# Adding the last product onto `out` in DRAM by a GpSimd DMA, instead of loading a partial sum and adding it on VectorE

## What was changed

Stage A stores its tiles straight into `out` instead of `acc_dram`. In the last stage the 16 loads are gone; ScalarE writes the scaled product into one of the two output buffers, and GpSimd issues a DMA that adds this buffer onto the tile of `out` in DRAM. The `acc_loaded` semaphores and the `accb` buffers go. GpSimd issues the addition of tile t-3 after it has scaled back tile t, and the last three at the end; ScalarE takes the result of tile t-2 after its other work of tile t, and waits for the addition of t-4, counted by `b_st`, before it writes that buffer again.

```diff
 # SyncE
-                sp.dma_start(acc_dram[bass.ds(t, 1)]..., tile_of(x_raw, t)).then_inc(a_st, 16)
+                sp.dma_start(out_rows[bass.ds(t, 1)]..., tile_of(x_raw, t)).then_inc(a_st, 16)
...
-            def load(t, p):
-                sp.dma_start(accb[p], acc_dram[bass.ds(t, 1)]...).then_inc(b_ld[p], 16)
-            def store(t, p):
-                sp.wait_ge(b_out, t + 1)
-                sp.dma_start(out_rows[bass.ds(t, 1)]..., outb[p]).then_inc(b_st[p], 16)
...
 # GpSimd
+            def add(t):
+                pool.wait_ge(b_out, t + 1)
+                g.dma_start(out_rows[t], outb[t % 2], accum_op=ALU.add).then_inc(b_st[t % 2], 16)
+
+            pool.wait_ge(a_st, 16 * NT)
             for t in range(NT):
                 h_scaled_back(t)
+                if t >= 3:
+                    add(t - 3)
+            for t in range(NT - 3, NT):
+                add(t)
 # VectorE
-            def result(t):
-                p = t % 2
-                v.wait_ge(b_ld[p], 16 * (t // 2 + 1))
-                if t >= 2:
-                    v.wait_ge(b_st[p], 16 * (t // 2))
-                v.wait_ge(b_mm, t + 1)
-                V.scalar_tensor_tensor(out=outb[p], in0=ps[:, p, :], scalar=sdh, in1=accb[p], op0=ALU.mult,
-                                       op1=ALU.add).then_inc(b_out, 1)
 # ScalarE
+            def result(t):
+                p = t % 2
+                if t >= 2:
+                    act.wait_ge(b_st[p], 16 * (t // 2))
+                act.wait_ge(b_mm, t + 1)
+                A.activation(outb[p], ps[:, p, :], ACT.Copy, scale=sdh).then_inc(b_out, 1)
...
             for t in range(NT):
                 b_highs(t)
                 if t + 2 < NT:
                     b_kept(t + 2)
                     b_magic(t + 2)
+                if t >= 2:
+                    result(t - 2)
+            result(NT - 2)
+            result(NT - 1)
```

More of the change, by code:

```diff
@@ L146, in ffn_kernel @@
         ht = RX[:, 0:2 * FP].bitcast(F16).rearrange("p (b s f) -> p b s f", b=2, s=2)
-        accb = [RX[:, 2 * FP + p * D:2 * FP + (p + 1) * D] for p in range(2)]
         outb = [RX[:, 2 * FP + (2 + p) * D:2 * FP + (3 + p) * D] for p in range(2)]
@@ L218, in ffn_kernel @@
         b_mm, b_out = sem("down_product"), sem("out_ready")
-        b_ld = [sem(f"acc_loaded{p}") for p in range(2)]
-        b_st = [sem(f"out_stored{p}") for p in range(2)]
+        b_st = [sem(f"out_added{p}") for p in range(2)]
         class Quant:
@@ L315, in store_acc @@
                 sp.wait_ge(a_acc, t + 1)
-                sp.dma_start(acc_dram[bass.ds(t, 1)].rearrange("a p d -> p (a d)"), tile_of(x_raw, t)).then_inc(a_st, 16)
+                sp.dma_start(out_rows[bass.ds(t, 1)].rearrange("a p d -> p (a d)"), tile_of(x_raw, t)).then_inc(a_st, 16)
             for f in range(FT):
@@ L324, in _ @@
                 store_acc(t)
-            sp.wait_ge(a_st, 16 * NT)
-            sp.wait_ge(h_mm, 3 * NT)
-            def load(t, p):
-                sp.dma_start(accb[p], acc_dram[bass.ds(t, 1)].rearrange("a p d -> p (a d)")).then_inc(b_ld[p], 16)
-            def store(t, p):
-                sp.wait_ge(b_out, t + 1)
[L334 to L343, removed]
             for p in range(2):
@@ L1242, in _ @@
                     b_scaled(t + 2)
-                if t >= 2:
-                    result(t - 2)
             b_lows(NT - 1)
-            result(NT - 2)
-            result(NT - 1)
         @block.scalar
```

## The program it belongs to

```python
xn = _layernorm(x)                                   # x: (2, 1024, 512) f32, 2048 rows of 512
attn = einsum('bsk,nk->bsn', xn, w_attn * block_mask)
xq, wg, wu = (nvfp4_qdq(v[:, up_reorder_index], 128) for v in (xn, w_gate, w_up))
h  = silu(xq @ wg.T) * (xq @ wu.T)                   # 2048 x 1376
hq = nvfp4_qdq(h[:, down_reorder_index], 128)
wd = nvfp4_qdq(w_down[:, down_reorder_index], 128)
ffn = hq @ wd.T * mlp_output_scale + xn @ lr_A @ lr_B
out = x + attn + ffn
```

## Baseline

| | before |
|---|---|
| median of 3 runs | 567.11 us |
| the profiled execution's own time | 564.84 us |
| its span | 563.0 us |
| TensorE busy | 498.4 us (89%) |
| VectorE busy | 433.8 us (77%) |
| ScalarE busy | 198.4 us (35%) |
| GpSimd busy | 120.6 us (21%) |
| chain of waits, whole span | PE 73%, DVE 13%, DMA 4%, ACT 3% |
| granted TensorE clock, mean | 0.972 |

### Its profile

The page is one execution under the profiler, slowest core; times in us unless marked ns, Lnnn a source line. Parts: engine busy times, 40 slices in busy tenths (PEclk is TensorE's granted clock), DMA queues, the critical chain, the costliest instruction groups (busy, mean ns, idle before and its releaser), DMA issues.

```text
span 563.0 us, 8313 instructions
## 1 busy us (share of the span) xinstructions
PE 498.4 (89%) x2734; PEld 283.9 (50%) x2734; DVE 433.8 (77%) x779; ACT 198.4 (35%) x360; POOL 120.6 (21%) x118
## 2 busy tenths in 40 slices
PE   5557469997999999999999989999717999999997
PEld 2335445554555555445444446666514555555553
DVE  2889948878778887755767347878799999999951
ACT  2665434332544444422231103232332442442320
POOL 6720252350222212270000000000013313313310
PEclk9999789999999999999999999999957999999999
DMA  8994789983010000060000000000100221221221
GB/s 264 387 385 163 253 261 363 383 300 145 19 39 20 20 0 0 1 189 17 0 0 0 0 0 2 1 1 0 39 0 0 76 63 50 75 72 40 75 75 38
DMA packets 28232, 53.67 MB, mean 95 GB/s; under 512 B 5456, under 2 KB 10576, under 8 KB 28208
## 3 DMA queue, kind: packets, MB, share of 16 engines
q1 hardware_dynamic: 22816, 34.75, 17.5%
q0 software_dynamic: 5392, 18.62, 10.0%
HBM read 32.19 MB, written 21.17 MB: 95 GB/s over the span
## 4 chain that ended last, share of the span: by engine, by line
PE 73%; DVE 13%; DMA 4%; ACT 3%; issue 3%; POOL 2%; SPq 1%; DVEq 0%; ACTq 0%; POOLq 0%
PE ps L463 20%; PE ps L465 20%; PE ps L464 20%; PE ps L454 11%; DMA RH<-in_L_attn_data_dram 2%; DVE RX L844 1%; DVE amx L840 1%; DMA gate_up_turned_dram<-RH 1%; DVE RW L814 1%; DMA RH<-gate_up_turned_dram,uix 1%; PE ps L560 1%; DVE RH L1021 1%; POOL RH L374 1%; ACT RH L1385 1%; DVE RW L748 1%
## 5 line engine op out<-in xcount | busy, mean ns | idle before, releaser
L463 PE MATMUL ps<-RW,RX 128*128 128x512 f16 (+1 forms) x448 | 161.8, 361 | 0.3 <-DVE RH L1021 0.3
L464 PE MATMUL ps<-RW,RX 128*128 128x512 f16 (+1 forms) x448 | 161.6, 361 | 0.0
L465 PE MATMUL ps<-RW,RX 128*128 128x512 f16 (+1 forms) x448 | 161.5, 361 | 0.0
L454 PE MATMUL ps<-ident,RW 128*128 128x128 f32 x300 | 49.2, 318 | 31.6 <-POOL RW L410 13.1
L1021 DVE SCALAR_TENSOR_TENSOR RH<-ps,sc,RH 128x512 f32 (+2 forms) x48 | 32.7, 681 | 48.9 <-ACT RH L1385 48.9
L463 PE MATMUL ps<-RD,RX 128*128 128x512 f16 x176 | 67.0, 380 | 0.0
L464 PE MATMUL ps<-RD,RX 128*128 128x512 f16 x176 | 67.0, 380 | 0.0
L465 PE MATMUL ps<-RD,RX 128*128 128x512 f16 x176 | 66.9, 380 | 0.0
L465 PEld LDWEIGHTS ps<-RW,RX 128*128 128x128 f16 (+1 forms) x448 | 43.9, 98 | 44.7 <-issue 0.6
L1385 ACT ACTIVATE RH<-ps,sc 128x512 f32 (+2 forms) x48 | 30.7, 641 | 98.6 <-PE ps L465 98.6
L463 PEld LDWEIGHTS ps<-RW,RX 128*128 128x128 f16 (+1 forms) x448 | 43.9, 98 | 41.2 <-DVE RH L1021 1.0
(11 more groups left out here) (141 smaller groups left out, 714.4 us busy)
## 6 DMA issues: line engine op xcount, KB each, us to landing
RH<-in_L_attn_data_dram SPq DMA_DIRECT2D x8, 512.0 KB, 10.2
x_turned_dram<-RX SPq DMA_DIRECT2D x16, 256.0 KB, 4.6
gate_up_turned_dram<-RH SPq DMA_DIRECT2D x4, 1024.0 KB, 6.0
acc_dram<-RH SPq DMA_DIRECT2D x16, 256.0 KB, 4.2
RX<-acc_dram SPq DMA_DIRECT2D x16, 256.0 KB, 2.7
out_dram<-RX SPq DMA_DIRECT2D x16, 256.0 KB, 2.0
RD<-in_L_ffn_w_down_dram SPq DMA_DIRECT2D x1, 2752.0 KB, 16.7
gate_up_turned_dram<-RH SPq DMA_DIRECT2D x2, 768.0 KB, 8.1
```

The costliest lines, as they stand in the source:

```text
L454: return nc.tensor.transpose(dst, src, ident[:, :])
L463: nc.tensor.matmul(dst, lh, rh, start=first, stop=False)
L464: nc.tensor.matmul(dst, lh, rl, start=False, stop=False)
L465: return nc.tensor.matmul(dst, ll, rh, start=False, stop=last)
```

## Timing with the edit

Change in run time: +1.0%.

| | before | after |
|---|---|---|
| median | 566.96 us (4 runs, 562.88 to 567.15) | 571.54 us (4 runs, 570.12 to 572.64) |
| the profiled execution's own time | 564.84 us | 570.12 us |
| its span | 563.0 us | 568.2 us |
| start of the last matmul to end of span | 3.74 us | 8.95 us |

The kernel became slower: the ratio is 1.0105, with a 95% interval of 1.0075 to 1.0135. By the medians that is 4.6 us, by the two profiled executions 5.3 us. The fourth row of the table is worked out from the timelines: the last matmul starts at 559.26 us before and at 559.25 us after, so all of the 5.2 us by which the spans differ lies behind TensorE's work.

The account below looks back on a forecast made before the run. The prediction took TensorE to bound the last stage once filled, leaving only the tail to change: 567.1 - 0.1 (shorter copy) + (4.6 - 2.0) (later landing) = 569.6 us, range 567.7 to 572.0.

Parts of the forecast that it names:

- TensorE bounds the stage, so what VectorE is relieved of buys nothing: Last stage from 430 us: TensorE is busy all of every window, so relieving VectorE gains nothing until the last matmul.
- No new stall in the steady part, since the additions have time to land: Last stage, steady part: each addition has most of one tile's 8.3 us to land before its buffer is wanted.
- The last transfer takes 4.6 us to land instead of 2.0 us, and that is all that the tail gains: Tail: the last transfer, through GpSimd's queue and reading `out` first, lands in 4.6 us instead of 2.0 us.
- a shorter copy: Tail: ScalarE's copy of the last result may be 0.1 us shorter than before.
- A contiguous write from GpSimd's queue may land nearly as fast as SyncE's, and the addition may cost nothing visible: Tail: it grows by under 1 us, giving 567.6 us; no chance of its own stated.
- The way to a larger loss: Last stage: an addition over about 8 us holds ScalarE's result, then TensorE; time above 572 us; no own chance stated.

## Afterwards

### Why the prediction was wrong

The forecast was 569.6 us, slower by 2.5 us, because the last transfer would take GpSimd's queue. The direction was right and the size far too small: the medians say 4.6 us, the traces 5.2 us, and the ratio of 1.0105 is about 6 us. The measured 571.54 us lies within the range of 567.7 to 572.0 us, but that is owed to the width of the range: nothing in the sum, and neither of the two ways out of it, contained what took the time.

**The main cause.** On the last line of the program every engine runs a closing instruction, DRAIN, and then they all meet; the program ends when the last drain is over. GpSimd's is over 6.4 us after the end of a DMA instruction, and the change moves GpSimd's last instruction, which ended at 542.1 us of the span, to the very end. In the trace after, the last addition's instruction ends at 561.56 us, its data have landed at about 564.6 us, and the drain is over at 567.9 us; the span closes at 568.2 us. The number that shows it by itself: with the kernel before left as it was but for one 0.10 us memset that GpSimd runs after the last result, the kernel took 568.50 us against 565.19 us, a ratio of 1.0066 (1.0038 to 1.0093), and the tail, from the start of the last matmul to the end of the span, grew by 3.0 us of the change's 5.2 us. The other 2.2 us are read from the traces and no run shows them apart: the DMA instruction itself (0.86 us where the memset has 0.10), a drain that ends 6.4 us after a DMA instruction where it ends 5.1 us after a memset or a tensor operation, and 0.1 us by which the last addition starts later behind the last matmul than the memset did.

**TensorE bounds the stage, so what VectorE is relieved of buys nothing.** Right. TensorE is busy for 25.00 of 25 us before and after, and its last matmul starts at 559.26 and 559.25 us. VectorE now begins its closing drain at 546.5 us instead of 559.8 us, and those 13 us are worth nothing.

**No new stall in the steady part, since the additions have time to land.** Right. With only the last tile put back on SyncE and VectorE, and fifteen additions left to GpSimd, the kernel took 565.72 us against 565.19 us, a ratio of 0.9996 (0.9972 to 1.0021). VectorE now waits more for ScalarE (17.3 us in the last stage against 0.4 us), and TensorE does not feel it.

**The last transfer takes 4.6 us to land instead of 2.0 us, and that is all that the tail gains.** This is the step that failed. The addition landed in 3.9 us, so this term was 0.7 us too large. But the sum stopped at the landing of the data and took for granted that the 0.4 us from there to the end of the span would stay. It became 3.6 us, since GpSimd's drain now ended last. Counted as the prediction counted, the 5.2 us are 1.9 us of landing (forecast: 2.6), about 0.2 us of later issue, 560.70 against 560.55 us (forecast: 0.1 us earlier, for a shorter copy), and some 3.1 us between landing and end (forecast: nothing). The drain could be read before: in the kernel before it lasted 7.4 us and ended 5.1 us after the end of GpSimd's last operation, 16 us before the engines met. Added to the end of the DMA instruction even those 5.1 us give a later end than the landing does, so the landing should have dropped out of the sum altogether.

That the 4.6 us came near the 3.9 us is in part luck. They stood on the gathers of GpSimd's queue (3.7 to 4.4 us) plus half a microsecond for reading `out`, for which no row was given; in the runs a contiguous write from that queue lands in 2.3 us and the addition takes 1.6 us more, so two misses partly cancelled. And a better figure would have put the forecast farther off: with the addition replaced by a plain write, which lands in 2.3 us, the kernel still took 570.43 us against 565.19 us, a ratio of 1.0101 (1.0073 to 1.0130).

The Trainium skill, VectorE: DVE Perf Modes, section "The DRAIN you can't avoid", gives the drains of the runtime's preamble and postamble as about 12 ns on all five engines. The drains that matter here stand on the program's own last line, and no run shows whether the page means them too. SyncE's agrees with its figure (13 ns); GpSimd's took 5.18 us behind the memset and 7.24 us behind the addition, and for these the measurement decides.

**A contiguous write from GpSimd's queue may land nearly as fast as SyncE's, and the addition may cost nothing visible.** This was the prediction's way to a smaller loss, 567.6 us. Its first half was right, 2.3 us against 2.0 us; its second was not, since the addition took 1.6 us more. A fast landing would not have helped either, as the plain write's time shows. The way to a larger loss, an addition of over 8 us that holds ScalarE and then TensorE, did not occur: it took 3.9 us. The Trainium skill, DMA: Bandwidth & Descriptors, section "Anatomy of one DMA — SWDGE (gpsimd) path", fits such a transfer as 2.0 us plus bytes over 436e3 per us, by which 256 KB would take an estimated 2.6 us; the trace's 2.3 us is near it, and the addition's 3.9 us is not covered by it.

### What to carry to other kernels

Before work is moved to GpSimd's queue, ask when its last instruction will run: if it becomes the last of the program, add the drain (here 5.1 us after a compute instruction, 6.4 us after a DMA instruction) to the tail, and compare that with the landing of the last transfer, for the later one ends the kernel. Leaving the last tile to another engine's queue removes the cost and keeps the rest of the change, as the ratio of 0.9996 shows here; it also shows that this rest gains nothing. Where TensorE is busy for all of a stage, as here, relief for VectorE and fewer loads are worth nothing, even when VectorE is 99% busy.

### What the runs showed of the hardware that was not expected

GpSimd's closing drain is long even when there is nothing left to move: it is over 5.1 us after the end of a 128x1 memset of 0.10 us, and 5.1 us after the end of a 128x1248 `tensor_tensor`. After a DMA instruction it is 6.3 to 6.4 us, the same whether the transfer landed 2.3 or 3.9 us after its issue. What the engine does in that time no run here shows.

It is not what any drain of GpSimd takes. Each program also has a drain on each engine at its very start, and in the kernel with the memset GpSimd's comes there beside four memsets of 128x1, 0.10 us each (duration in ns, then start in us):

```profile
L1514 POOL MEMSET const-bfloat16-1.0<- x1: 101/101/101, 0.3 to 0.3; 128x1 bf16 x1
L1514 POOLq DRAIN  x1: 167/167/167, 0.3 to 0.3; - x1
```

That is 0.17 us, against 5.18 us for the one behind the memset at the end. Between the two GpSimd has done its whole program, 61 gathers by its DMA queue among it. So a small last instruction does not make a drain long by itself; whether earlier DMAs of that queue do, or something else, is not shown, and a program in which GpSimd issues none may have no such tail.

An addition onto DRAM keeps the DMA engines busy about three times as long as a plain write of the same 256 KB. The windows with the last transfer, first of the change and then of the kernel with the plain write (the last two columns are the busy share of the 16 DMA engines and GB/s):

```profile
562.00:564.00 2.00, 0.00 (x0) 0.00 (x0) 0.00 (x0) 0.00 (x0) 0.00 (x0) 0.50 0.99 123
```

```profile
560.00:562.00 2.00, 0.00 (x0) 0.00 (x0) 0.00 (x0) 0.00 (x0) 0.21 (x1) 0.87 0.34 131
```

A share of 0.99 against 0.34 of two microseconds, for about the same bytes; it cost no time here, since neither landing ends its kernel. The section "SWDGE vs HWDGE vs iDMA" of the Trainium skill's page DMA: Bandwidth & Descriptors says that only GpSimd's queue can add during a DMA; no run here tried another queue.
